# The last expert tiles as halves of 64 rows in pairs, in a routed feed-forward after cross attention

**Profiler page.** The page is one execution under the profiler, slowest core; times in us unless marked ns, Lnnn a source line. Parts: engine busy times, 40 slices in busy tenths (PEclk is TensorE's granted clock), DMA queues, the critical chain, the costliest instruction groups (busy, mean ns, idle before and its releaser), DMA issues.

```text
span 167.2 us, 4163 instructions
## 1 busy us (share of the span) xinstructions
PE 134.8 (81%) x1200; PEld 117.6 (70%) x1201; DVE 83.3 (50%) x520; ACT 93.3 (56%) x215; POOL 96.3 (58%) x144
## 2 busy tenths in 40 slices
PE   6999999989988189599409983406999999999990
PEld 2776767756664099499309982405999999999990
DVE  3799998879898076564205353013122333222320
ACT  2566868597547247387026740302568787788620
POOL 6578878858757574426740077772434554455544
PEclk9999999999996759999956999555599999999998
DMA  4899999501014203121142011111444000101000
GB/s 119 206 271 294 372 316 292 127 22 49 32 36 115 65 16 100 50 47 54 52 114 65 0 52 48 47 51 47 118 110 125 32 22 19 49 31 35 23 7 4
DMA packets 20096, 15.20 MB, mean 91 GB/s; under 512 B 6622, under 2 KB 16994, under 8 KB 20074
## 3 DMA queue, kind: packets, MB, share of 16 engines
q1 hardware_dynamic: 17570, 10.62, 24.1%
q0 software_dynamic: 2272, 4.27, 7.7%
q10 hardware_dynamic: 232, 0.04, 0.1%
HBM read 10.12 MB, written 5.26 MB: 92 GB/s over the span
## 4 chain that ended last, share of the span: by engine, by line
PE 64%; DVE 13%; issue 10%; another core or an unknown queue 9%; ACT 2%; POOL 1%; DVEq 0%; ACTq 0%; POOLq 0%
PE banks_o L1355 21%; PE banks_v L1346 11%; PE bank_q L1346 8%; PE bank_p L1346 4%; PE bank_x L1338 3%; PE bank_s L1215 3%; PE banks_o L1292 3%; PE bank_q L1248 2%; DVE rows L725 2%; PE bank_s L1257 2%; PE bank_x L1231 2%; DVE stats L738 1%; DVE minus_max L687 1%; PE banks_v L1268 1%
## 5 line engine op out<-in xcount | busy, mean ns | idle before, releaser
L1355 PE MATMUL banks_o<-w_sb,hT 128*128 x312 | 45.0, 291 | 12.0 <-ACT hT L557 6.8
L1355 PEld LDWEIGHTS banks_o<-w_sb,hT 128*128 128x128 f32 x312 | 40.9, 205 | 12.9 <-issue 12.8
L433 POOL DMA_INDIRECT scratch<-rows,row_at x32 | 31.5, 984 | 25.7 <-DVE row_at L704 18.4
L951 DVE SCALAR_TENSOR_TENSOR tok<-banks_o,tok 128x128 f32<-128x128 f32 x39 | 13.7, 351 | 64.7 <-PE banks_o L1355 37.1
L448 POOL DMA_INDIRECT out_dram<-tok x21 | 20.7, 986 | 16.0 <-DVE tok L951 9.3
L448 POOL DMA_INDIRECT out_dram<-tok,token_at x18 | 17.7, 982 | 15.7 <-DVE tok L951 14.5
L491 ACT COPY w_now<-w_sb 128x512 f32 x39 | 23.6, 605 | 0.0
L1346 PE MATMUL banks_v<-toknT,w_now 128*128 128x128 f32 x160 | 23.3, 293 | 0.0
L551 ACT ACTIVATE tokn<-tok 128x128 f32<-128x128 f32 x39 | 18.9, 486 | 7.7 <-remote 3.1
L1346 PEld LDWEIGHTS banks_v<-toknT,w_now 128*128 128x128 f32 x160 | 21.7, 210 | 0.0
L557 ACT ACTIVATE hT<-banks_v 128x512 f32<-128x512 f32 x20 | 11.9, 597 | 17.1 <-PE banks_v L1346 8.2
(11 more groups left out here) (178 smaller groups left out, 240.4 us busy)
## 6 DMA issues: line engine op xcount, KB each, us to landing
tok<-scratch SPq DMA_DIRECT2D x39, 66.0 KB, 1.9
w_sb<-in_L_ffn_W_dram SPq DMA_DIRECT2D x1, 2048.0 KB
x_all<-in_x_dram SPq DMA_DIRECT2D x7, 256.0 KB, 4.0
ctx<-in_ctx_dram SPq DMA_DIRECT2D x8, 128.0 KB, 3.8
scratch<-pad_rows SPq DMA_DIRECT2D x1, 528.0 KB
scratch<-rows,row_at POOLq DMA_INDIRECT x32
out_dram<-tok POOLq DMA_INDIRECT x21
out_dram<-tok,token_at POOLq DMA_INDIRECT x18
```

Of the source, the lines that this page charges most:

```text
L433: nc.gpsimd.indirect_dma_start(out=scratch, out_offset=bass.IndirectOffsetOnAxis(ap=row_at[:, g * GT + t:g * GT + t + 1], axis=0), in_=row ...
L951: nc.vector.scalar_tensor_tensor(out=tok[j][:, 0:D], in0=y_ps[j % 2], scalar=tok[j][:, SCALE:TOKEN], in1=tok[j][:, 0:D], op0=ALU.mult, op1 ...
L1355: last = nc.tensor.matmul(y_ps[j % 2], hT[j % DEEP][:, c * P:(c + 1) * P], w2_sb[:, bass.ds(w_at[j] + c * D, D)], start=(c == 0), stop=(c ...
```

**Timings so far.**

- time, median of three: 170.57 us (170.25 to 171.57)
- the profiled execution's own time: 168.94 us
- its span in the trace: 167.2 us
- TensorE busy: 134.8 us (81%)
- ScalarE busy: 93.3 us (56%)
- VectorE busy: 83.3 us (50%)
- GpSimd busy: 96.3 us (58%)
- mean granted clock of TensorE: 0.893

**Task.**

```python
def reference(x, ctx_512, g_xattn, g_ffn, ...):
    ...
    def _L0_ffn_ref(hidden_states, Wr, br, W1, W2):
        x = hidden_states.reshape(-1, h)
        route = jax.nn.sigmoid(x @ Wr + br)
        max_prob = jnp.max(route, axis=1, keepdims=True)
        max_ind = jnp.argmax(route, axis=1)
        out = jnp.zeros_like(x)
        for e in range(n_experts):
            mask = (max_ind == e)[:, None].astype(x.dtype)
            y = jax.nn.gelu(x @ W1[e], approximate=False) @ W2[e]
            out = out + mask * y
        out = out * max_prob
        return out.reshape(b, s, h)
    x = x + jnp.tanh(g_xattn[0]) * _L0_xattn_ref(_layernorm(x, axis=-1), ctx_512, ctx_512, ...)
    x = x + jnp.tanh(g_ffn[0]) * _L0_ffn_ref(_layernorm(x, axis=-1), ...)
    return x
```

**Change tried.** The first 25 tiles stay as they are. The rows left over are cut into 21 halves of 64 rows, each of one expert, and halves p and p + 11 share one tile of 128 rows (ten pairs; the eleventh half is alone). The two halves of a pair have different experts' weights in general. In a pair's up each half is a matmul with 128 weight columns (of its own expert) and 64 moving ones. In its down each half has 64 weight columns (its tokens), 128 moving ones, and writes one half of the output's partitions. VectorE copies the second half's up weights; the second half's down weights are loaded from DRAM, 256 KB a pair. The table gets a sixth stage. Every later step takes the 64 rows of the single half alone.

```diff
-    FFN_TILES = (N + E * (P - 1)) // P
+    H = P // 2
+    FULL = (N - E * (P - 1)) // P + 1
+    HALVES = (N - FULL * P + E * (H - 1)) // H
+    PAIRS = HALVES - HALVES // 2
+    PAIRED = HALVES // 2
+    FFN_TILES = FULL + PAIRS
     REGION = N + P
-    STAGES = [(NG - 5, 5), (NG - 4, 9), (NG - 3, 13), (NG - 1, 21), (NG, FFN_TILES)]
+    STAGES = [(NG - 5, 5), (NG - 4, 9), (NG - 3, 13), (NG - 1, 21), (NG, FULL), (NG, FULL + HALVES)]
     STAGE_TILES = [(0 if s == 0 else STAGES[s - 1][1], t) for s, (_, t) in enumerate(STAGES)]
     STAGE_OF_GROUP = [min(s for s, (groups, _) in enumerate(STAGES) if g < groups) for g in range(NG)]
     STAGE_AT = {groups: s for s, (groups, _) in enumerate(STAGES)}
     BATCHES = [(0, 0, 5), (1, 5, 4), (2, 9, 4), (3, 13, 4), (3, 17, 4),
-               (4, 21, 4), (4, 25, 4), (4, 29, 4), (4, 33, 3), (4, 36, 3)]
+               (4, 21, 4), (5, 25, 4), (5, 29, 4), (5, 33, 3)]
+    PAIR_BATCHES = [(0, 4), (4, 4), (8, 3)]
+    SECOND_AT = {0: 4, 4: 3, 7: 3}
...
+        w1_second = [sb(f"w1_second_{i}", [P, F]) for i in range(SECONDS)]
+        w2_second = [sb(f"w2_second_{p}", [P, FC * D]) for p in range(PAIRED)]
...
+        def parts(j):
+
+            return P if j < FULL + PAIRED else H
+
+        def loads(j):
+
+            return 32 if FULL <= j < FULL + PAIRED else 16
...
+            first_regs, second_regs, expert_regs = (
+                [sp.alloc_register(f"{name}{m}") for m in range(4)] for name in ("first", "second", "expert"))
+
+            def load_half(p, h, r):
+                at = sp.snap(r, min_val=0, max_val=E * REGION - H)
+                sp.dma_start(tok[FULL + p][h * H:h * H + H, :], scratch[bass.ds(at, H), :]).then_inc(tok_in[FULL + p], 16)
+
+            def load_w2_second(p, r):
+                at = sp.snap(r, min_val=0, max_val=(E - 1) * F)
+                sp.dma_start(w2_second[p][:].rearrange("p (c d) -> p c d", d=D),
+                             W2.rearrange("e f d -> (e f) d")[bass.ds(at, F), :].rearrange("(c p) d -> p c d", p=P)
+                             ).then_inc(w2_second_in[p], 16)
+
+            sp.wait_ge(table_ready, LAST_STAGE + 1)
+            sp.wait_ge(guards_written, 16)
+            for first, n in PAIR_BATCHES:
+                seconds = min(n, PAIRED - first)
+                at = FULL + PAIRS + first
+                sp.reg_load(first_regs[0:n], tile_at[0:1, FULL + first:FULL + first + n])
+                sp.reg_load(second_regs[0:seconds], tile_at[0:1, at:at + seconds])
+                sp.reg_load(expert_regs[0:seconds], weights_at[0:1, at:at + seconds])
+                for u in range(n):
+                    load_half(first + u, 0, first_regs[u])
+                    if u < seconds:
+                        load_half(first + u, 1, second_regs[u])
+                        load_w2_second(first + u, expert_regs[u])
...
+                at = tok[j][:, TOKEN:ROW].bitcast(I32) if j < FULL else token_at[0:n, j - FULL:j - FULL + 1]
                 nc.gpsimd.indirect_dma_start(
                     out=out_tok, out_offset=bass.IndirectOffsetOnAxis(ap=at, axis=0),
-                    in_=tok[j][:, 0:D], in_offset=None, bounds_check=N - 1, oob_is_err=False).then_inc(tok_out, 16)
+                    in_=tok[j][0:n, 0:D], in_offset=None, bounds_check=N - 1, oob_is_err=False).then_inc(tok_out, 16)
...
+                if n == P:
+                    nc.scalar.activation(hT[j % DEEP][:], h_ps[j % DEEP], ACT.Gelu).then_inc(gelu_done, 1)
+                else:
+                    nc.scalar.activation(hT[j % DEEP][:].rearrange("f (c t) -> f c t", t=P)[:, :, 0:n],
+                                         h_ps[j % DEEP].rearrange("f (c t) -> f c t", t=P)[:, :, 0:n], ACT.Gelu
+                                         ).then_inc(gelu_done, 1)
...
+                if s == COUNT_STAGE:
+                    nc.vector.tensor_copy(counts[:], cnt_ps[s][0:1, :])
+                    nc.vector.tensor_scalar(count_up[LAST_STAGE][:], cnt_ps[s][0:1, :], float(H - 1), None, ALU.add)
+                nc.vector.tensor_copy(count_up[s][:], cnt_ps[s][0:1, :]).then_inc(counts_copied, 1)
...
+            def copy_w1_second(p):
+
+                if 0 <= p < PAIRED:
+                    after(dve, h_done, FULL + p - SECONDS)
+                    nc.vector.tensor_copy(w1_second[p % SECONDS][:], w1_sb[:, bass.ds(second_at[p], F)]
+                                          ).then_inc(w1_second_copied, 1)
...
+                    place_tiles(4)
+                    cap_ends(4)
+                    take_now(4)
+                    take_tiles(4)
+                    count_tiles(5)
+                if j == 13:
+                    count_left(5)
+                    sum_tiles(5)
+                    pass_experts(5)
+                    move_rows(5)
                     find_last_rows()
-                if j == 13:
-                    place_tiles(4)
+                if j == 14:
+                    place_tiles(5)
                     shift_last_tiles()
+                    halve_row_numbers()
+                copy_w1_second(j + 3 - FULL)
                 mask_repeats(j + 1)
+                if j + 4 - FULL in SECOND_AT:
+                    experts_of_seconds(j + 4 - FULL)
...
+            def up_pair(j):
+
+                p = j - FULL
+                firsts, seconds = w1_now[j % DEEP], w1_second[p % SECONDS]
+                if p < PAIRED:
+                    pe.wait_ge(w1_second_copied, p + 1)
+                for c in range(FC):
+                    for h, w in enumerate((firsts, seconds)[0:parts(j) // H]):
+                        tokens = slice(h * H, h * H + H)
+                        last = nc.tensor.matmul(h_ps[j % DEEP][:, c * P + h * H:c * P + h * H + H],
+                                                w[:, c * P:(c + 1) * P], toknT[j % DEEP][:, tokens],
+                                                start=True, stop=True)
+                last.then_inc(h_done, 1)
+
+            def down_pair(j):
+
+                p = j - FULL
+                if p < PAIRED:
+                    pe.wait_ge(w2_second_in[p], 16)
+                for c in range(FC):
+                    last = nc.tensor.matmul(y_ps[j % 2][0:H, :], hT[j % DEEP][:, c * P:c * P + H],
+                                            w2_sb[:, bass.ds(w_at[j] + c * D, D)], start=(c == 0), stop=(c == FC - 1))
+                    if p < PAIRED:
+                        last = nc.tensor.matmul(y_ps[j % 2][H:P, :], hT[j % DEEP][:, c * P + H:c * P + P],
+                                                w2_second[p][:, c * D:(c + 1) * D], start=(c == 0), stop=(c == FC - 1))
+                last.then_inc(y_done, 1)
             def up(j):
                 if j < FFN_TILES:
                     pe.wait_ge(toknT_copied, j + 1)
                     pe.wait_ge(w1_copied, j + 1)
                     after(pe, gelu_done, j - DEEP)
+                    if j >= FULL:
+                        up_pair(j)
+                        return
                     for c in range(FC):
                         last = nc.tensor.matmul(h_ps[j % DEEP][:, c * P:(c + 1) * P],
                                                 w1_now[j % DEEP][:, c * P:(c + 1) * P], toknT[j % DEEP][:],
@@ -1351,6 +1488,9 @@
             def down(j):
                 pe.wait_ge(gelu_done, j + 1)
                 after(pe, y_added, j - 2)
+                if j >= FULL:
+                    down_pair(j)
+                    return
```

More of the change, by code:

```diff
@@ L17 @@
 DEEP = 4
+SECONDS = 3
 NORMED = 4
@@ L58, in attention_moe @@
     LAST_STAGE = len(STAGES) - 1
+    COUNT_STAGE = LAST_STAGE - 1
     RSTD2_AT = {0: 1, 3: 2, 5: 3, 8: 4, 11: 5, 17: 6, 23: 7}
@@ L68, in attention_moe @@
     assert sum(n for _, _, n in BATCHES) == FFN_TILES and max(n for _, _, n in BATCHES) <= RING
+    assert (FULL, HALVES) == (25, 21) and PAIRS == PAIRED + 1
     assert D == P and S == 64 and KD == 64 and GT * P == 512 and NG == 8 and F == 512
@@ L156, in attention_moe @@
         tile_row = sb("tile_row", [1, MOST])
+        half_row = sb("half_row", [1, MOST])
         ones_e = sb("ones_e", [1, E])
-        weights_at = sb("weights_at", [1, FFN_TILES], I32)
-        tile_at = sb("tile_at", [1, FFN_TILES], I32)
-        counts = [sb(f"counts_{s}", [1, E]) for s in range(len(STAGES))]
+        weights_at = sb("weights_at", [1, FULL + HALVES], I32)
+        tile_at = sb("tile_at", [1, FULL + HALVES], I32)
+        counts = sb("counts", [1, E])
         count_up = [sb(f"count_up_{s}", [1, E], I32) for s in range(len(STAGES))]
@@ L187, in attention_moe @@
         row_no = sb("row_no", [P, 1])
-        skip = sb("skip", [P, MOST])
-        token_at = sb("token_at", [P, MOST], I32)
+        row_half = sb("row_half", [P, 1])
+        skip = sb("skip", [P, PAIRS])
+        token_at = sb("token_at", [P, PAIRS], I32)
         tok = [sb(f"tok_{j}", [P, ROW]) for j in range(FFN_TILES)]
@@ L267, in attention_moe @@
         toknT_done, h_done, y_done = sem("toknT_done"), sem("h_done"), sem("y_done")
```

(115 more changed lines are left out.)

**Predicted.** TensorE was taken to bound the last stage: fourteen tiles at 26.5 us become ten pairs at 2.15 us and a single half at about 1.5, 23.0 us, a gain of 3.5. Forecast 167.0 us, range 162.5 to 173.5.

**Effect.** New time over old: 1.030, so slower.

The changed kernel takes 174.88 us, the kernel before 170.41 us (medians of ten runs each, taken together); the ratio is 1.030, 95% interval 1.026 to 1.035. It is slower, where 167.0 us was forecast. A kernel's time here is the median of all its runs, while a ratio is taken from its fast runs alone, those within 1.5% of its fastest, so the two need not match exactly.

A forecast was written before the change was run, and what follows sets the result against it.

The forecast's parts named there:

- the price of a pass of the up: In a pair's up on TensorE: weight load sets the pace at 0.068 us a pass, sixteen passes 1.09 us.
- A full tile's pass: In a full tile's matmul on TensorE: 0.89 / 8 = 0.111 us a pass of 128 moving columns.
- The down in column halves: In a pair's down on TensorE: sixteen passes to alternating array halves overlap, 0.95 us.
- The strongest way to the slow side: Pair's down: column halves do not overlap, down 1.78 us, pair 2.98, kernel about 175 us; slower in all 0.21.
- The transpose between two forms: Transpose in each pair on TensorE: taken at 0.11 us, with no cost for changing forms.
- The sum: Last stage: ten pairs at 2.15 us and a single half at 1.5 take 23.0 us against 26.5, gaining 3.5.
- The table, the loads and the copies: Beside the pairs: VectorE has room for the longer table in its 10.5 us wait; the 256 KB loads should just hold.
- The load queue: Queue of the token loads: a pair asks some 3.3 us by bytes against 2.15 of TensorE, about 20 us of lead.
- The unnamed wait of VectorE: VectorE waits 10.5 us for something unnamed; new code may move unnamed waits a microsecond or two either way.

The follow-up runs named there:

- the six variants: Changed kernel with a pair's up at 32 or 128 moving columns or in column halves, or first expert's weights alone in up, down or both: 164.13 to 176.12 us.

**Why the prediction was wrong.**

**The main cause.** The change makes the kernel slower because each pair's up needs sixteen loads of 128 float32 weight columns instead of eight, and such a load sets the time of a pass at 0.11 us however few columns are moved through it ("moving" columns are what streams past the loaded weights). An up takes 1.73 us in place of 0.89. In ten pairs that is 8.4 us, more than the 3 x 1.89 = 5.7 us of the three tiles that the change saves. With moving columns of 32, 64 and 128 the pass took 0.107, 0.108 and 0.112 us on average over an up, and in the middle of it 0.112 us in all three, at the full granted clock (1.00 from 135 to 165 us, 2.4 GHz). With each load cut into two of 64 columns for the two halves of the array, the up took 1.08 us and the kernel 168.06 us. With the extra loads left out of the up alone it took 167.81 us, 7 us below the changed kernel.

A published rule gives nearly the same number. The Trainium skill, "TensorE: Matmul & The Clock Gate", section "LDWEIGHTS (loading the stationary operand)", puts a load at the number of its columns divided by 1.2, in ns: 128 columns are 107 ns. The trace agrees within 5%: the loads of the up's matmuls begin one every 0.112 us.

**The step that failed: the price of a pass of the up.** The forecast took 0.068 us a pass and got 1.09 us where 1.73 was measured, 0.64 us a pair too little. The 0.068 came from the router's transposes, which have 128 float32 weight columns as well but differ from a pass of the up in two ways: they use 32 rows of the array instead of 128, and they are transposes, which take one pass where a float32 matmul takes two. The trace of the kernel before tells which of the two counts. These are TensorE's weight loads, first by group (the number behind the busy time is the mean ns of one), then in the timeline, all at the full granted clock:

```profile
L1444 PEld LDWEIGHTS bank_s<-repeats,ones_row 1*128 1x128 f32 x2 | 0.3, 182 | 0.1
...
18.39 0.14 PEld L1278 LDWEIGHTS bank_p<-ident,probs 128*128 128x128 f32 x1 [0.24 <-ACT probs L535]
20.29 0.32 PEld L1299 LDWEIGHTS bank_q<-ident,qT 32*128 32x128 f32 x4 [0.19 <-ACT qT L518]
34.71 0.20 PEld L1278 LDWEIGHTS bank_p<-ident,probs 128*128 128x128 f32 x2 [0.98 <-ACT probs L535]
123.73 0.29 PEld L1444 LDWEIGHTS bank_s<-repeats,ones_row 1*128 1x128 f32 x2
```

The two loads of a matmul on a single row (L1444) begin 0.29 - 0.18 = 0.11 us apart, as the loads of the up do on 128 rows. The loads of transposes that follow one another begin 0.06 us apart on 128 rows (L1278, 0.20 - 0.14) and on 32 rows (L1299, the router's, (0.32 - 0.14) / 3). So the rows make no difference in either form, and the price of a transpose's load, about half, was taken for that of a matmul's. Why a transpose loads in half the time was not tried.

The same section of the Trainium skill says that a load on 32 rows takes the time of one on 128. These rows agree with it, within each of the two forms; the rule that the columns divided by 1.2 give the time does not hold for the transposes, at 0.06 us.

A full tile's pass, 0.111 us with 128 moving columns, was read as the cost of the stream. Load and stream last about the same there, and such a row alone can't say which of the two will be left when one is halved. The single-row matmul could have: it moves 18 columns only, and its loads begin 0.11 us apart.

**The down in column halves: right.** The forecast had the halves overlap, at 0.95 us a down. It took 1.03 us, sixteen passes where one after another they would have taken 1.78. The strongest way to the slow side that was named, a down in series at about 175 us, gave nearly the time that came, but it is not what happened: that 1.78 us was paid in the up, for another reason.

**The transpose between two forms: left out.** It was priced at 0.11 us and takes 0.26 us in a pair. With the down made whole again, it is back at 0.11 and the pair goes from 3.02 to 2.79 us, so changing between whole weights and column halves costs 0.23 us a pair. From the first pair's up to the last add it took 30.9 us in place of 32.8; the kernel then took 172.16 us. The Trainium skill, "TensorEngine Tiling (Array Packing)", section "Tiling Modes", says that changing the tiling mode drains TensorE. The 0.23 us fit that, but no run here shows the draining itself.

**The sum.** The pairs and the single half were forecast at 23.0 us. From the first pair's up to VectorE's last add there are 32.8 us, of which 0.95 are the down of the tile ahead, so they took 31.8: 10 x 0.87 more for the pairs (0.64 up, 0.15 transpose, 0.08 down). The fourteen tiles before took 27.4 - 0.89 = 26.5, as forecast. A gain of 3.5 us thus turned into a loss of 5.3.

**The table, the loads and the copies: right that they hold nothing up.** The first pair began 0.67 us later than the tile in its place (136.43 for 135.76 us). The load queue needed 1.97 us a pair, not the 3.3 forecast by bytes. With both matmuls of a pair priced like a full tile's, the pairs ran at 1.89 us without a gap and the kernel took 164.13 us. The unnamed wait of VectorE between 101 and 116 us grew by two microseconds, as allowed for, and began 1.5 us later (103.27 for 101.81 us). That so little of this 3.4 us reached the pairs is luck and no part of the forecast: behind the wait TensorE ran at half the clock (granted 0.50) from 113 to 121 us in the kernel before, but only from 116.5 to 119.4 us in the changed one. From the first up behind the wait to the first pair's up, or tile's up in its place, it took 22.3 us before and 19.5 us after. In the profiles of the six variants the first pair's up began anywhere from 133.5 to 137.8 us with the same code ahead of it, and the kernels' totals scatter more than their pair stages.

**What to carry to other kernels.**

Price a float32 matmul pass as the longer of its weight load and its stream, and take the two apart before halving one: where both are near 0.11 us, as with float32 tiles of 128 by 128, splitting the moving side doubles the loads and saves nothing. Take the price of a load from a matmul, not from a transpose (0.06 us here against 0.11). Where the work has to be split, split the weight side, so that both halves load and stream side by side (0.034 us a pass here against 0.108); here that took back the loss, at 168.06 us, and was not clearly faster than the kernel before. And count each change between whole weights and column halves, about 0.2 us a round trip, when the two forms alternate within a loop.

**What the runs showed that was not expected.**

- A matmul pass with float32 weights of 128 rows by 128 columns took 0.107 to 0.112 us for 32 to 128 moving columns. The loads of float32 matmuls began 0.11 us apart on 1 row as on 128, those of float32 transposes 0.06 us apart on 32 rows as on 128.
- Passes with bfloat16 weights of 128 by 128, in the counting matmuls of the kernel before, with 32 moving columns followed one another in 0.03 us, less than a third of the float32 load. In the timeline of TensorE of the kernel before:

```profile
23.31 0.18 PE L1320 MATMUL bank_p<-region_part,ones_b 128*128 128x32 bf16 x1
23.34 0.18 PE L1321 MATMUL bank_p<-so_far,ones_b 128*128 128x32 bf16 x1
```

- A down in column halves took 1.03 us after an up with whole weights, but 0.88 us after an up in column halves.
- A load of 256 KB with 512-byte rows took 0.44 us of the queue's issue, less than two loads of 33 KB (1.14 us).
